# Gate weights as one set of 16 columns, and three bias terms in one contraction, in a vision tower on one core

**Trace summary.** The page is one execution under the profiler, slowest core; times in us unless marked ns, Lnnn a source line. Parts: engine busy times, 40 slices in busy tenths (PEclk is TensorE's granted clock), DMA queues, the critical chain, the costliest instruction groups (busy, mean ns, idle before and its releaser), DMA issues.

```text
span 152.4 us, 2919 instructions
## 1 busy us (share of the span) xinstructions
PE 140.2 (92%) x982; PEld 128.1 (84%) x982; DVE 116.0 (76%) x315; ACT 94.8 (62%) x222; POOL 33.2 (22%) x66
## 2 busy tenths in 40 slices
PE   6999999998779788996889998999999999999991
PEld 1888989788779767995768987999999999999990
DVE  1188997995967549989962879999777778697753
ACT  3007878899476467950139895957949495958500
POOL 7343493676077442003020000000000000000000
PEclk9999999999999999999999999999999999999999
DMA  4999930000000000000000218595160513200012
GB/s 133 409 401 405 397 124 0 0 0 9 0 0 0 0 4 0 0 0 0 2 4 0 38 70 264 159 268 171 47 183 6 127 54 110 71 0 0 4 39 77
DMA packets 6013, 13.62 MB, mean 89 GB/s; under 512 B 664, under 2 KB 1768, under 8 KB 6000
## 3 DMA queue, kind: packets, MB, share of 16 engines
q1 hardware_dynamic: 6000, 13.46, 26.5%
HBM read 13.00 MB, written 0.46 MB: 88 GB/s over the span
## 4 chain that ended last, share of the span: by engine, by line
PE 68%; DVE 9%; ACT 8%; issue 6%; DMA 4%; POOL 2%; SPq 1%; POOLq 1%; DVEq 0%; ACTq 0%
PE bank L1455 15%; PE bank L1456 7%; PE bank L1274 6%; PE bank L1276 5%; PE bank L1275 5%; PE bank L1278 5%; PE bank L1277 5%; PE bank L1234 4%; DMA pt<-in_patches_b 4%; PE bank L1305 3%; ACT hid_h L705 2%; ACT hid L687 2%; PE bank L1246 1%; PE bank L1426 1%; DVE m_l L955 1%
## 5 line engine op out<-in xcount | busy, mean ns | idle before, releaser
L1455 PE MATMUL bank<-e,hid_h 128*128 128x384 f32 (+1 forms) x120 | 34.3, 354 | 0.0
L687 ACT ACTIVATE hid<-bank,w_e 128x256 f32<-128x256 f32 (+1 forms) x48 | 23.9, 504 | 13.8 <-PE bank L1278 12.2
L1456 PE MATMUL bank<-e,hid_l 128*128 128x192 f32 (+1 forms) x120 | 30.1, 251 | 0.0
L1108 DVE TENSOR_TENSOR hid_l<-hid,hid_h 128x256 fp32r<-128x256 f32 (+1 forms) x48 | 21.1, 450 | 2.7 <-ACT hid_h L727 2.5
L1100 DVE TENSOR_TENSOR hid<-hid,pt 128x256 f32<-128x256 f32 (+1 forms) x36 | 16.1, 455 | 8.2 <-ACT hid L687 7.9
L727 ACT CAST hid_h<-hid 128x256 fp32r<-128x256 f32 (+1 forms) x48 | 19.7, 432 | 3.6 <-DVE hid L1100 3.6
L1455 PEld LDWEIGHTS bank<-e,hid_h 128*128 128x128 f32 (+1 forms) x120 | 21.2, 177 | 0.7
L1456 PEld LDWEIGHTS bank<-e,hid_l 128*128 128x128 f32 (+1 forms) x120 | 21.5, 179 | 0.0
L1274 PE MATMUL bank<-xa_h,e_h 128*128 128x256 f32 (+1 forms) x48 | 14.7, 307 | 0.9 <-issue 0.5
L1276 PE MATMUL bank<-xa_h,e_l 128*128 128x256 f32 (+1 forms) x48 | 14.2, 296 | 0.0
L1277 PE MATMUL bank<-xc,e_h 128*128 128x256 f32 (+1 forms) x48 | 14.2, 295 | 0.0
(11 more groups left out here) (226 smaller groups left out, 349.9 us busy)
## 6 DMA issues: line engine op xcount, KB each, us to landing
w_e<-in_first SPq DMA_DIRECT2D x8, 385.5 KB, 4.0
w_e<-in_second SPq DMA_DIRECT2D x8, 288.0 KB, 2.9
pt<-gate_rows SPq DMA_DIRECT2D x6, 288.0 KB, 4.8
pt<-in_patches_a SPq DMA_DIRECT2D x3, 448.0 KB, 4.2
pt<-in_patches_b SPq DMA_DIRECT2D x2, 480.0 KB, 5.8
w_m<-in_mlp SPq DMA_DIRECT2D x1, 768.0 KB, 10.1
w_in<-in_in_x SPq DMA_DIRECT2D x1, 642.0 KB, 7.3
w_m<-in_mlp SPq DMA_DIRECT2D x1, 576.0 KB, 8.6
```

The costliest lines, as they stand in the source:

```text
L687: a.activation(hid[:, chunk, t0:t0 + m], bk[:, 0:m], ACT.Gelu, bias=bias)\
L1108: v.tensor_tensor(hid_l[:, s * HC + c, t0:t0 + m], hid[:, s * HC + c, t0:t0 + m], hid_h[:, s * HC + c, t0:t0 + m].bitcast(F32), ALU.subtract)\
L1455: mm(both, hid_h[:, chunk0 + c, t0:t0 + m], pair, start=start and c == 0, stop=False)
L1456: ins = mm(high, hid_l[:, chunk0 + c, t0:t0 + m], w[:, c, 0, :], start=False, stop=stop and c == chunks - 1)
```

**Old kernel.**

- Time, median of 3 runs (lowest, highest): 154.71 us (154.38, 154.82)
- The profiled execution, and its span: 154.15 us, 152.4 us
- TensorE busy: 140.2 us (92%), 982 matmuls
- VectorE busy: 116.0 us (76%)
- ScalarE busy: 94.8 us (62%)
- GpSimd busy: 33.2 us (22%)
- Gate products, first half: five of 256 columns: first starts at 75.11 us, one each 0.12 us
- Gate products, second half: five of 320 columns: first starts at 81.44 us, one each 0.15 us
- Bias products: five of 384 columns: 102.72 to 103.85 us
- GpSimd's two 8x192 roundings of the biases: 56.42 us, 0.51 us each

**Task.**

```python
gate_scores = jnp.einsum('bsd,de->bse', x, Wg)            # Wg: 192 x 8
topk_scores, topk_idx = jax.lax.top_k(gate_scores, 2)
topk_probs = jax.nn.softmax(topk_scores, axis=-1)
h = gelu(jnp.einsum('bsd,edh->bseh', x, W1) + b1)         # hidden 384
y = jnp.einsum('bseh,eho->bseo', h, W2) + b2              # b2: 8 x 192
y_sel = jnp.take_along_axis(y, topk_idx[..., None], axis=2)
return jnp.sum(topk_probs[..., None] * y_sel, axis=2)
```

**Change tried.** The gate's weights become one tile `wg_both` whose columns 0 to 7 are the high and 8 to 15 the low parts. Three matmuls in place of five give 16 rows of scores: rows 0 to 7 from the high weights, 8 to 15 from the low ones. ScalarE copies 16 rows, TensorE turns 16, and VectorE adds the two sets with a reduction where it copied before. The low weights now also meet the activations' low parts.

For the biases, `b2s` has 192 columns and 72 rows: the high part in rows 0 to 7 and 32 to 39, the low part in 64 to 71. In `cs` rows 64 to 71 repeat the weights' high part; GpSimd writes this copy. There is one more load of the biases (8 x 192).

```diff
+STACK = 64 + EXPERTS
-        b2_sb = sb("b2_sb", [SPREAD, D])
+        b2_sb = sb("b2_sb", [STACK, D])
-        wg_h = sb("wg_h", [P, 2, EXPERTS], F32R)
-        wg_l = sb("wg_l", [P, 2, EXPERTS], F32R)
-        b2s = sb("b2s", [SPREAD, 2, D], F32R)
+        wg_both = sb("wg_both", [P, 2, 2 * EXPERTS], F32R)
+        b2s = sb("b2s", [STACK, D], F32R)
...
-        scoreT = rows[0:EXPERTS, :, :].rearrange("e k n -> e (k n)")[:, 0:T]
+        scoreT = rows[0:2 * EXPERTS, :, :].rearrange("e k n -> e (k n)")[:, 0:T]
-        cs = sb("cs", [SPREAD, T], F32R)
+        cs = sb("cs", [STACK, T], F32R)
...
+            sp.dma_start(b2_sb[64:STACK, :], b2).then_inc(ld_b2, 16)
...
-            pool.wait_ge(ld_b2, 32)
+            pool.wait_ge(ld_b2, 48)
             pool.wait_ge(b2_zeroed, 1)
-            for row in (0, 32):
-                g.tensor_scalar(b2s[row:row + EXPERTS, 0, :], b2_sb[row:row + EXPERTS, :], 1.0, 0.0, ALU.mult,
+            for row in (0, 32, 64):
+                g.tensor_scalar(b2s[row:row + EXPERTS, :], b2_sb[row:row + EXPERTS, :], 1.0, 0.0, ALU.mult,
                                 ALU.add).then_inc(b2_hi, 1)
-            pool.wait_ge(b2_hi, 2)
-            g.tensor_tensor(b2s[0:EXPERTS, 1, :], b2_sb[0:EXPERTS, :], b2s[0:EXPERTS, 0, :].bitcast(F32),
+            pool.wait_ge(b2_hi, 3)
+            g.tensor_tensor(b2s[64:STACK, :], b2_sb[64:STACK, :], b2s[64:STACK, :].bitcast(F32),
                             ALU.subtract).then_inc(b2_ready, 1)
+            pool.wait_ge(b2_ready, 1)
...
+            pool.wait_ge(cwT_hi, 1)
+            g.tensor_scalar(cs[64:STACK, :], cs[0:EXPERTS, :].bitcast(F32), 1.0, 0.0, ALU.mult, ALU.add)\
+                .then_inc(cwT_again, 1)
...
-                a.copy(scoreT[:, t0:t0 + m], bk[0:EXPERTS, 0:m]).then_inc(gate_read, 1)
+                a.copy(scoreT[:, t0:t0 + m], bk[0:2 * EXPERTS, 0:m]).then_inc(gate_read, 1)
...
-            v.tensor_copy(gs[:, 0:NT - 1, :].rearrange("p k e -> p (k e)"), bank[0][:, 0:(NT - 1) * EXPERTS])\
-                .then_inc(gs_done, 1)
+            score = bank[0][:, 0:2 * NT * EXPERTS].rearrange("p (k a e) -> p k e a", k=NT, a=2)
+            v.tensor_reduce(gs[:, 0:NT - 1, :], score[:, 0:NT - 1, :, :], AX.X, ALU.add).then_inc(gs_done, 1)
             m = TILES[-1][1]
-            v.tensor_copy(gs[0:m, NT - 1, :], bank[0][0:m, (NT - 1) * EXPERTS:NT * EXPERTS])\
-                .then_inc(gs_done, 1)
+            v.tensor_reduce(gs[0:m, NT - 1:NT, :], score[0:m, NT - 1:NT, :, :], AX.X, ALU.add).then_inc(gs_done, 1)
...
-                return product192(bk[0:EXPERTS, 0:m], wg_h, wg_l, 0, EXPERTS, t0, m)
+                dst = bk[0:2 * EXPERTS, 0:m]
+                mm(dst, wg_both[:, 0, :], xa_h[:, t0:t0 + m], start=True, stop=False)
+                mm(dst, wg_both[:, 0, :], xa_l[:, t0:t0 + m], start=False, stop=False)
+                return mm(dst, wg_both[:, 1, :], xc[:, t0:t0 + m], start=False, stop=True)
...
-                ins = turn_to(bank[0][0:m, k * EXPERTS:(k + 1) * EXPERTS], scoreT[:, t0:t0 + m],
-                              ident[0:EXPERTS, 0:EXPERTS])
+                ins = turn_to(bank[0][0:m, 2 * k * EXPERTS:2 * (k + 1) * EXPERTS], scoreT[:, t0:t0 + m],
+                              ident[0:2 * EXPERTS, 0:2 * EXPERTS])
...
             pe.wait_ge(b2_ready, 1)
+            pe.wait_ge(cwT_again, 1)
             pe.wait_ge(cwT_lo, 1)
             for k, (t0, m) in enumerate(TILES):
-                mm(TILE_BANK[k][0:m, 0:2 * D], cs[:, t0:t0 + m], b2s[:, :, :].rearrange("e a n -> e (a n)"),
-                   start=False, stop=False)
+                mm(TILE_BANK[k][0:m, 0:D], cs[:, t0:t0 + m], b2s[:, :], start=False, stop=False)
```

More of the change, by code:

```diff
@@ L297, in build @@
                                               sem("cwT_lo"))
+        cwT_again = sem("cwT_again")
         moe_done, sum_half, sum_done = sem("moe_done"), sem("sum_half"), sem("sum_done")
@@ L425, in _ @@
             g.memset(cs[:, :].bitcast(F32), 0.0).then_inc(zeroed, 1)
-            g.memset(b2s[:, :, :].bitcast(F32), 0.0).then_inc(b2_zeroed, 1)
+            g.memset(b2s[:, :].bitcast(F32), 0.0).then_inc(b2_zeroed, 1)
             pool.wait_ge(consts, 6)
@@ L807, in _ @@
             wg = vec[:, V_WGA:V_BIAS].rearrange("p (a e) -> p a e", a=2)
-            link(v.tensor_copy(wg_h[:, :, :], wg))
-            v.tensor_tensor(wg_l[:, :, :], wg, wg_h[:, :, :].bitcast(F32), ALU.subtract).then_inc(wg_ready, 1)
+            link(v.tensor_copy(wg_both[:, :, 0:EXPERTS], wg))
+            v.tensor_tensor(wg_both[:, :, EXPERTS:], wg, wg_both[:, :, 0:EXPERTS].bitcast(F32), ALU.subtract)\
+                .then_inc(wg_ready, 1)
             dve.wait_ge(consts, 1)
```

**After the run.** Run time went down by 0.51%.

The changed kernel takes 153.92 us (153.57 to 154.17, 8 runs) where the kernel before takes 154.82 us beside it: a ratio of 0.9949 with a 95% interval of 0.9935 to 0.9964, or 0.79 us less (0.0051 x 154.82). Medians and ranges are of all runs, but every ratio leaves out the few slow ones (two of the 8 of before, at 158.54 and 159.15 us).

What follows compares the result with a forecast made beforehand. TensorE was taken to bind most of the expert stage, but not the gate scores. With the gate worth about zero and the bias product saving 0.45 to 0.6 us, 154.71 - 0.5 = 154.2 us, range 153.7 to 154.8 us.

Steps and rivals of the forecast that it cites:

- the size of that saving: Five bias matmuls at 0.09 to 0.12 us each with 192 columns, against 0.21 us with 384, save 0.45 to 0.6 us.
- The gate, forecast at about zero: Gate scores: removing 2 x 0.12 and 2 x 0.15 us of TensorE products only lengthens its waits for VectorE and ScalarE.
- The rival, GpSimd's new copy of the weights holding up VectorE: Around 89.7 us, a 1.5 us copy delays VectorE throughout, giving 155.7 us; slower by over 0.3% got chance 0.1.

**Why the prediction was right in time and direction, and half wrong in its reason.**

The forecast was 154.2 us, 0.5 us under before, in a range of 153.7 to 154.8; the measured time is 153.92 us, 0.79 us under.

**The main cause: the bias product.** Five matmuls for the second biases of the experts took 0.70 us less of TensorE's time, measured from the product ahead of them to the second product behind them (1.47 us before, 0.77 us with that part of the change alone). TensorE waited for nothing behind them, so it came out whole: counted from one instruction that all kernels have ahead of the gate's second half, the last instruction of VectorE started 0.71 us sooner, and that kernel's ratio to before was 0.9945 (0.9926 to 0.9964).

**The step that failed: the size of that saving.** The prediction divided the 1.07 us from the first bias matmul to the next product by five, took 0.21 us for what 384 columns cost, set 0.09 to 0.12 us against it, and got 0.45 to 0.6 us, all from the width. The runs show two equal parts instead. With 192 columns and the old 40 rows of contraction the kernel saved 0.36 us of that stretch; with the old 384 columns and 72 rows, 32 of them added zeros, it also saved 0.36 us. The 0.21 us were a mean that held the way in and out. Between the second and the fifth bias product the starts were 0.17 us apart, and the trace had that price next to them: the expert product of 384 columns that starts at 102.37 us let the next start at 102.54. Of the 1.47 us, about 0.35 us were a stop of TensorE ahead of and behind the five products of 40 rows, and they go when these are 72 rows high. The prediction took the height for free, and it came out too small, 0.5 us for 0.71. The width alone, 0.34 to 0.36 us, lies under the 0.45 to 0.6 us that it was to bring. That the time fell into the range is thus in part luck: the width was taken too dear and the height at nothing, and the two errors work against each other.

The Trainium skill (TensorEngine Tiling (Array Packing), Key Properties) says: "Changing tiling mode (not just tile) drains the TensorE", and it lists arrangements of the array with 64 rows and with 128 (Tiling Modes). If a contraction of 40 rows is run in the first and one of 72 in the second, the trace agrees: weight loads stop running ahead at the change and the stretch is about 0.35 us longer. Which arrangement a product ran in no trace shows, so this cause is argued; the price of the two heights, 40 and 72, is measured. At which number of rows between them it changes wasn't tried, though a product of 64 rows in the trace of before shows the late weight load as well (last part).

**The gate, forecast at about zero because TensorE waits for other engines there: right to 0.07 us, for that reason.** In the first half 0.22 us less work only lengthened the wait for VectorE's normalised rows, 0.35 us before and 0.57 after. In the second half ScalarE's copies of the scores start straight after a cast, so that the turn of the scores came only 0.07 us sooner. With the gate changed alone the kernel took 0.9989 of before (0.9972 to 1.0006). That the cast is what held it is shown by moving the copies ahead of the cast: with three gate products the turn came another 0.22 us sooner, with the five of before not at all, where ScalarE then waited 0.25 us for TensorE. Adding the two sets of scores by a reduction cost nothing that lasts (0.22 us against 0.19 of the copy before); TensorE took up the finished weights 0.06 us sooner than before, counted from that common instruction.

**The rival, GpSimd's new copy of the weights holding up VectorE: it didn't come about.** The estimate of 1.5 us, three times an 8 x 192 operation, was over twice too long: 8 x 576 values took 0.67 us. VectorE's instructions beside it kept their times, 2.28 us against 2.27 and 0.95 against 0.95, and so did TensorE's first product behind them, 0.10 us after the remainder's end in both kernels.

**What to carry to other kernels.**

Before dividing a group of matmuls by their number, look at its ends: a weight load that starts late (idle time put down to "issue" in the row of weight loads, PEld) and a following product that is longer than its like belong to the way in and out and not to the columns. A neighbour of the same width gives the price without the ends. Short contractions between full-height ones are worth trying taller, with zeros if need be: here 32 rows of zeros saved as much as halving the columns. And work taken off TensorE ahead of a hand-over to another engine is worth something only if that engine was waiting for it; here it had a cast of its own first, and the saving had to be paired with a change in that engine's order.

**What the runs showed of the hardware.**

- Five products of 40 rows between products of 128 cost about 0.35 us more in all than five of 72 rows, with 192 and with 384 columns alike: idle 0.22 us of the weight loads on the way in, and behind them a product whose successor starts after 0.22 us where 0.12 us is usual. TensorE's turn of the finished weights, before, shows the late load with 64 rows: the loads of four tiles of 128 rows run without a pause, and that of the fifth, of 64 rows, starts after an idle 0.22 us. That hints at a border between 64 and 72 rows, but no run changed the height of that turn.

```profile
87.10 0.45 PEld L1519 LDWEIGHTS bank<-ident,cw 128*8 128x8 f32 x4
87.77 0.08 PEld L1519 LDWEIGHTS bank<-ident,cw 64*8 64x8 f32 x1 [0.22 <-issue]
```

- The turn of the gate's scores, 8 rows high, shows a like sign in TensorE's timeline of before: in the lines below the product behind it, the first, is 0.41 us long and the next starts after 0.25 us, where the later ones follow at 0.15 us. No run gave that turn more rows than 16, so this is only a likeness.

```profile
83.47 0.41 PE L1274 MATMUL bank<-xa_h,e_h 128*128 128x320 f32 x1
83.72 0.31 PE L1275 MATMUL bank<-xa_l,e_h 128*128 128x320 f32 x1
83.87 0.31 PE L1276 MATMUL bank<-xa_h,e_l 128*128 128x320 f32 x1
```

- GpSimd's time on 8 rows grew slower than the count of values: before, two operations of 8 x 192 took 1.02 us; the one of 8 x 576 took 0.67 us.
- Over the eight traces the last patch products start anywhere from 13.52 to 14.28 us. What holds them differs: in the trace of the change the early ones start 0.32 us apart in place of 0.16, in that of the gate alone TensorE waits 0.67 us for the second set of patches. From there to the turn of the last normalised rows it is 64.43 to 64.52 us in all of them. The start alone makes spans differ by up to 0.76 us, nearly what this whole change gained, and intervals counted inside the traces part theories that the times can't.
